# Four expert MLP layers in split fp32r: where the last slab is cut

**Profile.** The page is one execution under the profiler, slowest core; times in us unless marked ns, Lnnn a source line. Parts: engine busy times, 40 slices in busy tenths (PEclk is TensorE's granted clock), DMA queues, the critical chain, the costliest instruction groups (busy, mean ns, idle before and its releaser), DMA issues.

```text
span 1421.9 us, 16186 instructions
## 1 busy us (share of the span) xinstructions
PE 1411.2 (99%) x6329; PEld 1173.0 (82%) x6329; DVE 588.6 (41%) x956; ACT 732.8 (52%) x1172; POOL 629.9 (44%) x401
## 2 busy tenths in 40 slices
PE   8999999999999999999999999999999999999998
PEld 7888888888888888888888888888888888888888
DVE  5766543344443344432444423444334444234443
ACT  3555555555554454554544544545545555555554
POOL 4455443443724554254542545425543473354420
PEclk9999999999999999999999999999999999999999
DMA  9551111102111021111112112111120331232311
GB/s 216 106 126 45 45 60 35 56 30 59 60 58 31 30 74 45 59 31 58 47 43 60 51 39 60 44 46 59 30 59 30 89 89 42 77 89 66 84 30 30
DMA packets 119117, 85.03 MB, mean 60 GB/s; under 512 B 69744, under 2 KB 102656, under 8 KB 119040
## 3 DMA queue, kind: packets, MB, share of 16 engines
q1 hardware_dynamic: 118304, 83.77, 21.7%
q10 hardware_dynamic: 736, 0.21, 0.1%
HBM read 75.58 MB, written 8.39 MB: 59 GB/s over the span
## 4 chain that ended last, share of the span: by engine, by line
PE 98%; DMA 0%; SPq 0%; DVE 0%; POOL 0%; issue 0%; ACT 0%; DVEq 0%; POOLq 0%
PE hid_ps L382 16%; PE hid_ps L383 16%; PE hid_ps L384 16%; PE out_ps L400 16%; PE out_ps L402 16%; PE out_ps L401 16%; DMA w_raw<-w 0%; SPq L196 0%; POOL w_lo L269 0%; ACT w_hi L482 0%; DVE blocks L627 0%; DVE xn_lo L667 0%; POOL rstd L326 0%; DVE resid L663 0%; DVE resid L603 0%
## 5 line engine op out<-in xcount | busy, mean ns | idle before, releaser
L590 DVE TENSOR_TENSOR h_lo<-hid_ps,h_hi 128x512 fp32r<-128x512 f32 (+1 forms) x520 | 355.1, 683 | 802.9 <-ACT hid_ps L477 802.6
L269 POOL TENSOR_TENSOR w_lo<-w_raw,w_hi 128x1024 fp32r<-128x1024 f32 x128 | 310.0, 2426 | 536.8 <-ACT w_hi L482 533.2
L382 PE MATMUL hid_ps<-xn_hi,w_hi 128*128 128x512 f32 (+1 forms) x1040 | 402.9, 387 | 2.5 <-DVE xn_lo L667 2.4
L383 PE MATMUL hid_ps<-xn_lo,w_hi 128*128 128x512 f32 (+1 forms) x1040 | 402.4, 387 | 0.0
L384 PE MATMUL hid_ps<-xn_hi,w_lo 128*128 128x512 f32 (+1 forms) x1040 | 402.2, 387 | 0.0
L400 PE MATMUL out_ps<-h_hi,w_hi 128*128 128x512 f32 (+1 forms) x1040 | 401.6, 386 | 0.0
L401 PE MATMUL out_ps<-h_lo,w_hi 128*128 128x512 f32 (+1 forms) x1040 | 401.2, 386 | 0.0
L402 PE MATMUL out_ps<-h_hi,w_lo 128*128 128x512 f32 (+1 forms) x1040 | 401.2, 386 | 0.0
L476 ACT ACTIVATE h_hi<-hid_ps,b_cols 128x512 fp32r<-128x512 f32 (+1 forms) x264 | 178.8, 677 | 319.7 <-PE hid_ps L384 319.7
L476 ACT ACTIVATE h_hi<-hid_ps 128x512 fp32r<-128x512 f32 x256 | 153.2, 599 | 351.8 <-PE hid_ps L384 351.8
L382 PEld LDWEIGHTS hid_ps<-xn_hi,w_hi 128*128 128x128 f32 x1040 | 196.0, 188 | 42.8 <-issue 2.6
(11 more groups left out here) (69 smaller groups left out, 307.1 us busy)
## 6 DMA issues: line engine op xcount, KB each, us to landing
w_raw<-w SPq DMA_DIRECT2D x128, 512.0 KB, 4.0
out<-blocks SPq DMA_DIRECT2D x60, 128.0 KB, 2.5
blocks<-x SPq DMA_DIRECT2D x32, 128.0 KB, 3.5
resid<-x SPq DMA_DIRECT2D x24, 128.0 KB, 4.6
x<-x SPq DMA_DIRECT2D x8, 128.0 KB, 4.7
out<-blocks SPq DMA_DIRECT2D x6, 64.0 KB, 2.1
out<-blocks ACTq DMA_DIRECT2D x2, 64.0 KB, 2.2
resid<-b ACTq DMA_DIRECT2D x2, 32.0 KB
```

The costliest lines, as they stand in the source:

```text
L269: nc.gpsimd.tensor_tensor(lo, raw, hi.bitcast(F32), ALU.subtract).then_inc(ready, 1)
L382: nc.tensor.matmul(o, w1_hi[:, c, cols], hi, start=(c == 0), stop=False)
L383: nc.tensor.matmul(o, w1_hi[:, c, cols], lo, start=False, stop=False)
L590: nc.vector.tensor_tensor(h_lo[:, n % LAG, 0:t1 - t0], hid_ps[:, n % LAG, 0:t1 - t0], h_hi[:, n % LAG, 0:t1 - t0].bitcast(F32), ALU.subtra ...
```

**Timings so far.**

| what | value |
|---|---|
| time, median of 3 (range) | 1421.62 us (1421.21 to 1421.64) |
| profiled execution: time, span | 1423.76 us, 1421.9 us |
| PE busy | 1411.2 us, 99% of the span |
| DVE, ACT, POOL busy | 588.6, 732.8, 629.9 us |
| share of PE in the chain that ended last | 98% |
| matmul records | 6329 |
| DVE transpose of 512 and of 256 columns | 694 and 446 ns |
| last matmul starts, last transpose starts, last stores issued | 1416.88, 1418.29, 1418.77 us |
| granted TensorE clock, mean | 0.997 |

**Task.**

```python
x = x + _L0_conv_ref(_gn(x), w1, b1, w2, b2)    # gelu (tanh), biases
x = x + _L1_conv_ref(_gn(x), wi, wo)            # gelu (exact)
x = x + _L2_conv_ref(_gn(x), wi, wo)            # gelu (exact)
x = x + _L3_conv_ref(_gn(x), w1, b1, w2, b2)    # gelu (tanh), biases
# each: h = gelu(einsum('..nd,df->..nf', x, w1) + b1), 256 -> 1024
#       out = einsum('..nf,fd->..nd', h, w2) + b2,    1024 -> 256
```

**Modification.** The last slab's second cut moves from token 256 to token 384: part 1 has 384 tokens, part 2 has 128. The stores are cut at the same place.

```diff
 PLACE = {t[:3]: n for n, t in enumerate(TILES)}
-TOKENS = [(0, N), (0, N // 2), (N // 2, N)]
+CUT = N - P
+TOKENS = [(0, N), (0, CUT), (CUT, N)]
...
             for q in range(Q):
-                sp.dma_start(out_v[output_slab(LAST, 1), q, :, 0:T // 2, :],
-                             blocks[q * B:(q + 1) * B, 1, 0:T // 2, :]).then_inc(y_stored[1], 16)
+                sp.dma_start(out_v[output_slab(LAST, 1), q, :, 0:CUT // B, :],
+                             blocks[q * B:(q + 1) * B, 1, 0:CUT // B, :]).then_inc(y_stored[1], 16)
             sp.wait_ge(y_turned, J * E + 1)
             for q in range(0, Q, 2):
-                sp.dma_start(out_v[output_slab(LAST, 1), q, :, T // 2:T, :],
-                             blocks[q * B:(q + 1) * B, 1, T // 2:T, :]).then_inc(y_stored[1], 16)
+                sp.dma_start(out_v[output_slab(LAST, 1), q, :, CUT // B:T, :],
+                             blocks[q * B:(q + 1) * B, 1, CUT // B:T, :]).then_inc(y_stored[1], 16)
...
             act.wait_ge(y_turned, J * E + 1)
             for q in range(1, Q, 2):
-                act.dma_start(out_v[output_slab(LAST, 1), q, :, T // 2:T, :],
-                              blocks[q * B:(q + 1) * B, 1, T // 2:T, :]).then_inc(y_stored[1], 16)
+                act.dma_start(out_v[output_slab(LAST, 1), q, :, CUT // B:T, :],
+                              blocks[q * B:(q + 1) * B, 1, CUT // B:T, :]).then_inc(y_stored[1], 16)
```

**Estimate beforehand.** TensorE was taken to bound the kernel where the change acts: 1421.6 us before, plus 4.5 us on TensorE, minus 0.7 us for the shorter tail and stores, gives 1425.4 us, range 1423.4 to 1428.0.

**Effect.** New time over old: 1.0027, so close to no change.

| | before | after |
|---|---|---|
| median of 9 runs | 1421.64 us (1420.87 to 1422.84) | 1425.24 us (1424.43 to 1426.84) |
| profiled execution: time, span | 1423.76 us, 1421.9 us | 1426.05 us, 1424.2 us |
| granted TensorE clock, mean | 0.997 | 0.997 |

The ratio of the times is 1.0027, with a 95% interval of 1.0018 to 1.0036: the change costs 3.6 us, and the interval runs from 2.6 to 5.1 us.

The account below looks back on a forecast made before the run.

Parts of the forecast that it names:

- TensorE bounds the stretch: In the last slab, matmuls start back to back on TensorE and the other engines catch up inside the three-tile lag.
- a line through the paces at 512 and 256 columns: Matmul step of 0.107 us per 256 columns over a fixed 0.013 us: 0.173 us at 384, 0.067 at 128.
- The load floor: In the second part, each matmul's own 128x128 weight load sets 0.113 us per matmul, 10.9 us for the part.
- TensorE +4.5 us: Last slab's two parts: TensorE needs 27.5 us (16.7 first part, 10.9 second) against 23.0 us before, 4.5 us more.
- Two additions and two transposes: Behind the last matmul: about 0.14 us goes per operation at 128 columns, 0.5 us in all.
- The last stores: At the kernel's end: they move half the bytes, estimated at 0.2 us less.
- VectorE's longer finish: First part's finish holds VectorE about 0.5 us longer, but its result is due just in time; counted as nothing.
- The way to no change: Second part: weight load hides behind 128-column matmuls, TensorE keeps 0.067 us each, only the shorter tail is left: 1420.9 us.
- the far side: Narrow fp32r matmuls run like f32 ones, 0.23 us each: 15.5 us more on TensorE, about 1436 us; one chance in ten.

**Why the prediction was right, and which terms were off.**

The forecast was 1425.4 us, slower by over 0.2%; measured were 1425.24 us, 3.60 us or 0.27% more than before, with an interval of 0.18 to 0.36%. The mechanism was the one forecast. That the sum came within 0.2 us is in part luck: in the traces TensorE lost 0.3 us less and the tail gained 0.3 us more than forecast, which makes 3.2 us and not 3.8, and the medians of other executions lie 3.6 us apart.

The main cause, stated outright: each fp32r matmul in this kernel loads its own 128 weight columns, a load takes 0.112 us from start to start, and a matmul of 128 columns needs only about 0.06 us to pass. Cutting 512 tokens into 384 and 128 leaves the sum of columns as it was, but the 96 narrow matmuls can't go below the load. 96 x (0.1735 + 0.112) = 27.4 us stand against 192 x 0.120 = 23.0 us. With the matmuls of the narrow part reading 64 of their 128 weight columns, so that half of its output is not computed, they started 0.060 us apart and the kernel took 1422.15 us. With the slab cut at 320 and at 448, so that the narrow part has 192 or 64 columns, they stood 0.112 us apart as well as long as the granted clock was 1.00, so neither the moving columns nor the size of the output sets this pace.

Point by point:

- **TensorE bounds the stretch, and a line through the paces at 512 and 256 columns gives the others.** Held for wide matmuls: 384 columns took 0.173 us as forecast, 320 columns 0.147 us, and 448 columns 0.203 us where the line gives 0.200.
- **The load floor, taken as 0.113 us from narrow f32 matmuls at the start of the kernel.** Held: 0.112 us. The Trainium skill, TensorE: Matmul & The Clock Gate, section LDWEIGHTS (loading the stationary operand), sets the time of a load by its columns over 1.2, which is an estimate of 107 ns for 128; the trace agrees at a granted clock of 1.00, with 0.112 us from load to load (a load's own record lasts 0.19 us). The Trainium skill, TensorE: Matmul & The Clock Gate, section Back-to-back issue gap, has about 81 ns for a sustained 128-column matmul; with these fp32r weights the measured 112 ns decides. Where the granted clock fell to 0.50, in the run with 64 columns in the narrow part, the pace was 0.213 us.
- **TensorE +4.5 us.** Slightly too large: +4.21 us in the traces. 4.4 us is the difference of the two sums above. In the kernel before, TensorE also lost about 0.2 us ahead of its last six matmuls (starts at 1415.98, 1416.19 and 1416.41 us in place of 0.12 us apart), waiting for VectorE's low part of the hidden values; in the kernel after it did not. From the timeline of the kernel before:

```profile
1415.71 0.42 DVE L590 TENSOR_TENSOR h_lo<-hid_ps,h_hi 128x256 fp32r<-128x256 f32 x1 [1.01 <-ACT hid_ps L477]
...
1415.98 0.28 PE L402 MATMUL out_ps<-h_hi,w_lo 128*128 128x256 f32 x1
1416.19 0.39 PE L400 MATMUL out_ps<-h_hi,w_hi 128*128 128x256 f32 x1
1416.41 0.28 PE L401 MATMUL out_ps<-h_lo,w_hi 128*128 128x256 f32 x1
```

- **Two additions and two transposes shorter by 0.5 us.** Held: 0.53 us from the last matmul to the stores.
- **The last stores, estimated at 0.2 us less.** Mis-sized: 3.13 us fell to 2.68 us, 0.45 us. Together the tail gave 0.98 us and not 0.7. With the last part at 192 and at 64 tokens these stores took 2.74 and 2.56 us. Both misses, of TensorE and of the tail, are small beside the run-to-run spread of about 2 us.
- **VectorE's longer finish counted as nothing.** Held, but only because the loads hold TensorE at 1.34 us a tile. In the kernel after, VectorE delivered the tile that the first part's finish had delayed at about 1415.2 us, and TensorE came for it at 1415.58. With half the weight columns, and so matmuls 0.060 us apart, TensorE stood 1.5 us at that place.
- **The way to no change, loads hidden behind 128 columns (1420.9 us), and the far side, the pace of f32 at 0.23 us each (about 1436 us).** Neither came: the pace was 0.112 us. The far side was also added up a little low: 16.7 + 96 x 0.23 - 23.0 is 15.8 us and not 15.5, which gives 1436.7 us. Even with half the weight columns in the narrow part the kernel was at 1422.15 us, not under the one before, since TensorE then waited for VectorE.

That the narrow matmuls cost the same wherever they stand was shown by putting the part of 128 tokens first: TensorE's stretch was 30.02 us against 30.06, and the kernel took 1427.13 us, since the tail then handles 384 tokens and takes 6.16 us against 4.04.

**What to carry to other kernels.**

Before cutting matmuls narrower to shorten a tail, read from load start to load start what one weight load takes where nothing hides it, and stop where the moving columns pass faster than that: here 0.112 us, which the line of the wide matmuls (0.013 us + 0.107 us per 256 columns) reaches at about 237 columns, an estimate. Of the widths tried, 256 was the narrowest whose own pace, 0.120 us, lay above the load's. With parts of 320 and 192 tokens the kernel took 1422.69 us beside 1421.42, a difference that the interval (0.9998 to 1.0017) doesn't set apart from none. What a narrower last part gains is the work behind the last matmul, here 0.98 us, to be held against what the loads add over the columns' own time, times the number of matmuls: here 96 x (0.112 - 0.067) = 4.3 us. Two of each three matmuls in this kernel use the same weights (`h_hi,w_hi` and `h_lo,w_hi`) and load them each time; whether the second load could be spared was not tried.

**What the runs showed of the hardware that was not expected.**

- The granted clock fell to 0.50 in the middle of an unbroken stream of 64-column matmuls, with the engine shown as fully busy. In the stream of 128-column ones at the same pace, over the same 8 tiles, it stayed at 1.00. The load floor rose with the fall, from 0.112 to 0.213 us, and that cost 4.0 us. The cause of the fall stays open.
- Where no load holds them back, narrow matmuls follow each other faster than the line of the wide ones says, which gives 0.067 us for 128 moving columns and 0.040 for 64. Measured were 0.060 us for 128 columns with 64 weight columns, 0.06 us with 128 weight columns just behind a wide matmul, and 0.03 us for 64 columns there.
